# A fused transformer layer: gate values moved to another engine, and the first steps put in another order

**Profiler page.** The page is one execution under the profiler, slowest core; times in us unless marked ns, Lnnn a source line. Parts: engine busy times, 40 slices in busy tenths (PEclk is TensorE's granted clock), DMA queues, the critical chain, the costliest instruction groups (busy, mean ns, idle before and its releaser), DMA issues.

```text
span 884.0 us, 23975 instructions
## 1 busy us (share of the span) xinstructions
PE 857.7 (97%) x6856; PEld 782.2 (88%) x6856; DVE 633.5 (72%) x2712; ACT 621.0 (70%) x2108; POOL 678.4 (77%) x881
## 2 busy tenths in 40 slices
PE   5998899999999999999999999999998999999997
PEld 4676799999899998999989999899987999999997
DVE  5888667676676766767667676676767788778875
ACT  3686787787877878778787787877876655566653
POOL 2755888888988889888898888988888276667663
PEclk9999999999999999999999999999999999999999
DMA  9701000000000000000000000000003022211111
GB/s 317 251 2 45 1 2 8 0 6 0 6 6 0 6 0 6 6 0 6 0 6 6 0 6 0 6 6 0 6 1 115 13 60 59 59 54 44 52 46 42
DMA packets 20159, 27.63 MB, mean 31 GB/s; under 512 B 2240, under 2 KB 16320, under 8 KB 19616
## 3 DMA queue, kind: packets, MB, share of 16 engines
q1 hardware_dynamic: 19040, 26.81, 9.7%
q10 hardware_dynamic: 1056, 0.41, 0.2%
q0 software_dynamic: 32, 0.03, 0.1%
HBM read 22.99 MB, written 4.26 MB: 31 GB/s over the span
## 4 chain that ended last, share of the span: by engine, by line
PE 86%; DVE 5%; POOL 4%; issue 2%; ACT 1%; ACTq 0%; POOLq 0%; DVEq 0%
PE bank L588 18%; PE bank L616 10%; PE bank L447 10%; PE bank L448 10%; PE bank L449 9%; PE bank L599 9%; PE bank L567 3%; PE bank L573 3%; PE bank L574 3%; PE bank L568 3%; PE bank L569 3%; PE bank L485 2%; POOL probs L1550 1%; POOL rms_r L1515 1%; PE bank L669 1%
## 5 line engine op out<-in xcount | busy, mean ns | idle before, releaser
L1550 POOL TENSOR_TENSOR probs<-probs,row_inv 128x256 f32<-128x256 f32 (+1 forms) x256 | 209.8, 840 | 30.6 <-DVE row_inv L961 22.9
L1332 ACT ACTIVATE probs<-scored,row_min 128x128 f32<-128x128 f32 (+1 forms) x512 | 226.1, 445 | 1.1
L1342 ACT ACTIVATE pt<-bank 128x384 f32<-128x384 f32 x128 | 62.9, 492 | 117.8 <-PE bank L599 117.8
L933 DVE CUSTOM_DVE_ANT_0 scored<-bank,mask_pad 128x128 f32<-128x128 f32 x256 | 73.4, 287 | 99.3 <-issue 88.7
L1538 POOL TENSOR_TENSOR query<-pe_rot,pe_cos 64x256 f32<-64x256 f32 x128 | 92.8, 725 | 32.1 <-ACT query L1322 26.8
L588 PE MATMUL bank<-key_t,query 128*128 (+2 forms) x512 | 108.6, 335 | 1.7 <-POOL query L1540 1.5
L935 DVE CUSTOM_DVE_ANT_0 scored<-bank,mask_pad 128x256 f32<-128x256 f32 x256 | 107.6, 420 | 0.0
L599 PE MATMUL bank<-ident,probs 128*128 128x128 f32 x768 | 105.6, 274 | 1.5 <-DVE pt L954 1.0
L599 PEld LDWEIGHTS bank<-ident,probs 128*128 128x128 f32 x768 | 90.2, 141 | 17.7 <-POOL probs L1550 5.7
L588 PE MATMUL bank<-key_sw,query 128*128 (+2 forms) x512 | 104.7, 327 | 0.0
L1535 POOL TENSOR_TENSOR pe_rot<-pe_rot,rope 128x256 f32<-128x256 f32 x128 | 93.9, 734 | 9.9 <-DVE pe_rot L946 7.2
(11 more groups left out here) (163 smaller groups left out, 2682.2 us busy)
## 6 DMA issues: line engine op xcount, KB each, us to landing
mod_h<-mod_rows SPq DMA_DIRECT2D x16, 256.0 KB, 3.5
out_x<-f_out SPq DMA_DIRECT2D x15, 256.0 KB, 2.1
x_sb<-in_L_attn_hidden_states SPq DMA_DIRECT2D x3, 1024.0 KB, 15.7
mod_g<-mod_rows SPq DMA_DIRECT2D x16, 128.0 KB, 2.9
gate_a<-mod_rows SPq DMA_DIRECT2D x16, 128.0 KB, 2.9
qn_t<-in_L_ffn_w SPq DMA_DIRECT2D x2, 1024.0 KB, 7.7
wqn_nat<-in_wqn_rows SPq DMA_DIRECT2D x1, 1536.0 KB, 14.2
wmod_late<-in_L_wmod SPq DMA_DIRECT2D x1, 1024.0 KB, 12.2
```

The source lines that it names most:

```text
L1332: last = a(probs[:, p % 2, j, c], scored[:, p % 2, j, c], ACT.Exp, scale=-1.0, bias=row_min[:, p % 2, n:n + 1], accum_out=row_sum[:, p % 2 ...
L1550: last = g.tensor_tensor(part, part, inv[:, :, t:t + 1].broadcast_to([P, 2, n]), ALU.mult)
```

**Timings so far.**

- median of 3 runs: 886.65 us
- profiled execution: 885.55 us, span 884.0 us
- PE (TensorE) busy: 857.7 us, 97%
- DVE (VectorE) busy: 633.5 us, 72%
- ACT (ScalarE) busy: 621.0 us, 70%
- POOL (GpSimd) busy: 678.4 us, 77%
- granted TensorE clock: full in every slice
- chain that ended last: PE 86%, DVE 5%, POOL 4%, issue 2%, ACT 1%

**Computes.**

```python
mod = (silu(c) @ wmod).reshape(16, 6, 1, 256)
sa, ca, ga, sb, cb, gb = (mod[:, i] for i in range(6))
ga = (2 * (ga >= 0) - 1) * maximum(abs(ga), 0.25)
gb = (2 * (gb >= 0) - 1) * maximum(abs(gb), 0.25)
h = layernorm(x) * (1 + ca) + sa
x = x + ga * attention(h)      # q, kv projections, rmsnorm, rope, causal softmax, wo
h = layernorm(x) * (1 + cb) + sb
x = x + gb * ffn(h)            # router sigmoid, gelu(h @ w1 + b1) @ w2 + b2
```

**Change tried.** The two gate functions leave VectorE; GpSimd makes the gates in seven parts in steps 4, 5, 6, 8, 9, 10 and 11 of the loop. TensorE projects batch 0 before it turns batch 1. ScalarE runs an exponential on a dummy column, which brings its table, and the exponential of c before it issues four small loads. VectorE takes half of the third group's statistics and a quarter of the fourth's earlier. ScalarE copies the first latent rows one step of its queue earlier. `gate_sign` and `gate_abs` serve as scratch for the new parts.

```diff
@@ -223,6 +223,7 @@
         kv_scaled = sem("kv_scaled")
         vec_step = sem("vec_step")
         pool_step = sem("pool_step")
+        warm_set = sem("warm_set")
         exp_c = sem("exp_c")
         silu_done = sem("silu_done")
         s_modt = sem("s_modt")
@@ -685,9 +686,9 @@
                 up_part(0, g)
 
             turn_x(0)
-            turn_x(1)
             project_x(0, 0)
             project_x(0, 1)
+            turn_x(1)
             for b in range(B - 1):
                 if b + 2 < B:
                     turn_x(b + 2)
@@ -786,6 +787,7 @@
                 v.memset(spare[:, carried[0]:carried[0] + 1], 0.0)
 
 
+            v.memset(warm[:, :], 0.0).then_inc(warm_set, 1)
             v.memset(q_lo1[KW1:P, :].bitcast(F32), 0.0)
             dve.wait_ge(ld_c, 16)
             dve.wait_ge(exp_c, 1)
@@ -890,25 +892,6 @@
 
                 dve.wait_ge(s_mod, n + 1)
                 v.tensor_copy(mod_nat[:, n * 512:n * 512 + 512], bank[7][0:B, :]).then_inc(s_mod_sb, 1)
-
-            def gate_sizes():
-
-                dve.wait_ge(s_mod_sb, 2)
-                for n, part in enumerate((0, 3)):
-                    g = mod_nat[:, part * D:part * D + D]
-                    v.tensor_scalar(gate_sign[:, 0, n * D:n * D + D], g, 0.0, 2.0, ALU.is_ge, ALU.mult)
-                    last = v.scalar_tensor_tensor(out=gate_sign[:, 1, n * D:n * D + D], in0=g, scalar=-1.0, in1=g,
-                                                  op0=ALU.mult, op1=ALU.max)
-                link(last)
-
-            def gates():
-
-                link(v.tensor_scalar_max(gate_abs[:, :], gate_sign[:, 1, :], 0.25))
-                for n, part in enumerate((0, 3)):
-                    v.scalar_tensor_tensor(out=mod_out[:, part * D:part * D + D], in0=gate_sign[:, 0, n * D:n * D + D],
-                                           scalar=-1.0, in1=gate_abs[:, n * D:n * D + D], op0=ALU.add, op1=ALU.mult)
-                v.tensor_scalar_add(mod_out[:, D:2 * D], mod_nat[:, 2 * D:3 * D], 1.0)
-                v.tensor_copy(mod_out[:, 2 * D:3 * D], mod_nat[:, D:2 * D]).then_inc(mod_out_done, 1)
 
             def split_q(b, part):
 
@@ -1071,9 +1054,11 @@
             v.tensor_copy(mod_t[:, 0:2 * B], bank[7][:, 0:2 * B])
             v.tensor_scalar_add(mod_t[:, 2 * B:4 * B], bank[7][:, 2 * B:4 * B], 1.0).then_inc(mod_t_done, 1)
             statistics(1)
+            statistics(2, 0, 2)
             shift(1)
             normed(1)
-            statistics(2)
+            statistics(2, 1, 2)
+            statistics(3, 0, 4)
             shift(2)
             normed(2)
             for b in range(B):
@@ -1091,7 +1076,8 @@
                 if b in (1, 2):
                     modulation(b - 1)
                 if b == 0:
-                    statistics(3)
+                    for part in range(1, 4):
+                        statistics(3, part, 4)
                 if b in (2, 3):
                     statistics(4, b - 2, 2)
                 if b in (6, 7):
@@ -1101,10 +1087,6 @@
                 if 10 <= b < 14:
                     pe_low(b - 10)
                 rows(b)
-                if b == 11:
-                    gate_sizes()
-                if b == 12:
-                    gates()
             keep_k(B - 2)
             rotate(0, 1)
             base = step[0]
@@ -1227,12 +1209,14 @@
             n0, n1 = GROUPS[0]
             act.dma_start(x_sb[:, n0 * D:n1 * D].rearrange("p (n d) -> p n d", d=D),
                           x.rearrange("b (t p) d -> p (b t) d", p=P)[:, n0:n1, :]).then_inc(ld_x[0], 16)
+            act.wait_ge(warm_set, 1)
+            a(warm[:, :], warm[:, :], ACT.Exp)
+            act.wait_ge(ld_c, 16)
+            a(exp_t[:, :], c_t[:, :], ACT.Exp, scale=-1.0).then_inc(exp_c, 1)
             act.dma_start(rope_tok[:, :, :], rope_tokens.rearrange("(t p) n -> p t n", p=P)).then_inc(ld_small, 16)
             act.dma_start(qw[:, 0:1], q_norm_w[0:P].rearrange("(p a) -> p a", a=1)).then_inc(ld_small, 16)
             act.dma_start(qw[0:KW1, 1:2], q_norm_w[P:QL].rearrange("(p a) -> p a", a=1)).then_inc(ld_small, 16)
             act.dma_start(kw_col[:, :], kw_both.rearrange("(p a) -> p a", a=1)).then_inc(ld_small, 16)
-            act.wait_ge(ld_c, 16)
-            a(exp_t[:, :], c_t[:, :], ACT.Exp, scale=-1.0).then_inc(exp_c, 1)
 
             def modulated(n):
 
@@ -1414,6 +1398,8 @@
                 squares(b + 1, 0)
                 squares(b + 1, 1)
                 absorb(b)
+                if b == B - 2:
+                    latent_rows(0, 0)
                 if b >= 1:
                     keep_q(b - 1)
                 if 9 <= b < 13:
@@ -1422,7 +1408,6 @@
                     round_q(0, b - 5)
                 if b in (7, 8):
                     swap_key(0, b - 7)
-            latent_rows(0, 0)
             keep_q(B - 2)
             keep_latent(0)
             attention(0, first=True)
@@ -1526,7 +1511,31 @@
                     last = g.tensor_tensor(dst, runs(kr_cos[:, s, t, :]), runs(kr_sin[:, s, t, :]), ALU.add)
                 last.then_inc(p_norm, 1)
 
-            base_u = B + 1
+            def limited_gates(part):
+
+                raw = mod_nat[:, :].rearrange("b (n d) -> b n d", d=D)
+                lim = mod_out[:, :].rearrange("b (n d) -> b n d", d=D)
+                up, down = [gate_sign[:, n, :].rearrange("b (n d) -> b n d", d=D) for n in range(2)]
+                side = gate_abs[:, :].rearrange("b (n d) -> b n d", d=D)
+                if part == 0:
+                    pool.wait_ge(s_mod_sb, 2)
+                    link(g.tensor_scalar(up, raw[:, 0::3, :], 0.25, None, ALU.max))
+                    link(g.tensor_scalar(down, raw[:, 0::3, :], -0.25, None, ALU.min))
+                if part == 1:
+                    link(g.tensor_scalar(side, raw[:, 0::3, :], 0.0, None, ALU.is_ge))
+                if part == 2:
+                    link(g.tensor_tensor(up, up, side, ALU.mult))
+                if part == 3:
+                    link(g.tensor_scalar(side, raw[:, 0::3, :], 0.0, None, ALU.is_lt))
+                if part == 4:
+                    link(g.tensor_tensor(down, down, side, ALU.mult))
+                if part == 5:
+                    link(g.tensor_tensor(lim[:, 0::3, :], up, down, ALU.add))
+                if part == 6:
+                    g.tensor_scalar(lim[:, 1, :], raw[:, 2, :], 1.0, None, ALU.add)
+                    g.tensor_copy(lim[:, 2, :], raw[:, 1, :]).then_inc(mod_out_done, 1)
+
+            base_u = B + 1 + 7
 
             def finish_rope(b, p):
 
@@ -1616,6 +1625,8 @@
                 finish_keys(b)
                 if b in (3, 7):
                     token_rstd(3 + (b + 1) // 4)
+                if b in (4, 5, 6, 8, 9, 10, 11):
+                    limited_gates((4, 5, 6, 8, 9, 10, 11).index(b))
             attention(0, first=True)
             with pool.Fori(1, B - 1) as b:
                 attention(b)
```

**Outcome.** New time over old: 0.9964, so close to no change.

The changed kernel takes 883.31 us (median of 6 runs, 882.53 to 883.84), against 886.61 us for the kernel before: a ratio of 0.9964, 95% interval 0.9951 to 0.9976. It is 3.3 us faster, with an interval of 2.1 to 4.3 us.

What follows compares the result with a forecast made beforehand. Ahead of attention a loop across all engines was taken as the bound, from attention on a full TensorE. Front 1.7 plus gates 1.3 minus GpSimd 0.8 gave 2.2 us off 886.65: 884.4 us, range 882.4 to 886.7.

Steps and rivals of the forecast that it cites:

- the first 90 us: Stretch ahead of attention: whatever it gains is handed through to the end, as TensorE is full from attention on.
- the front: Start of the kernel: earlier table load, earlier statistics and batch 0 projected before batch 1 is turned, 1.7 us in all.
- The gates' return: End of folding: gates leaving VectorE, where the last projection stands 1.38 us for its rows, give 1.3 us back.
- The charge for GpSimd: Seven gate groups on GpSimd, the first with two operations, the last in a short step: 0.8 us charged.
- one root late: Slower case: GpSimd's operations delay root and rows by about half a microsecond each, 888.0 us; chance of slower 0.09.
- The table load: At the start, loaded before c arrives, it moves silu and the first statistics by 1.0 to 1.2 us.
- batch 0's projection, put ahead: At the start, batch 0 projected before batch 1 is turned; with the earlier statistics it adds an estimated 0.6 us.
- the early statistics: In the front, statistics pulled into VectorE's waits for the root; with batch 0's earlier projection, an estimated 0.6 us.
- The latent rows: Pulling them forward on ScalarE gives nothing, as ScalarE is barely held up there.

**Why the prediction held, and which of its terms did not.**

The predicted 884.4 us lies 1.1 us above the measured 883.31 us, and the direction was right. So was the step that the first 90 us hand their gain through to the end: of 2.57 us at attention's first matmul, 2.3 us are left in the span. But the sum had the wrong main part. It gave the front 1.7 us and the gates 0.5 us net (1.3 us back, 0.8 us charged for GpSimd); the runs give 1.15 and 2.0 us. The two errors have opposite signs, and that the total came out this close is in part luck.

**The main cause.** The kernel is faster because the gates left VectorE's steps 11 and 12. Moved alone, they make the kernel 2.0 us faster (884.35 against 886.34 us); put back on VectorE, with the rest of the change in place, they leave only 1.15 us of the gain (885.19 us). In those steps VectorE was 9.84 of 10 us busy from 70 to 80 us before and 8.13 us after, and the projections two steps on wait for its rows. From 20 to 110 us TensorE's projections waited 2.4 us for these rows before, 0.3 us after, 1.9 us with the gates back and 0.3 us with the gates alone moved.

**The gates' return was sized too small.** The prediction counted 1.3 us, from the single wait of 1.38 us ahead of the last projection. The trace shows three places between the turn of batch 13 and the last projection: the turn of batch 15 came 0.47 us sooner against batch 13's, the projection behind it 0.51 us sooner, the last projection 1.17 us sooner; together 2.15 us. The first of them was not VectorE's rows at all. Before, TensorE waited there for GpSimd's keys:

```profile
73.36 1.27 POOL L1515 TENSOR_TENSOR rms_r<-rms_var,half_neg 128x4 f32<-128x4 f32 x1
...
74.85 1.04 POOL L1526 TENSOR_TENSOR keys<-kr_cos,kr_sin 128x64 f32<-128x64 f32 x2
74.89 0.82 DVE L886 SCALAR_TENSOR_TENSOR wq_hl<-wqp_t,qw,wq_hl 64x512 fp32r<-64x512 f32 x1
...
75.94 0.44 PE L507 MATMUL bank<-ident,keys 128*128 128x128 f32 x2 [0.25 <-POOL keys L1526]
```

The keys took 1.04 us beside a split of weights that stood behind the gates in VectorE's queue, and 0.60 us in that step after; the root ahead of them, which began beside the gates, took 1.27 us, then 1.02 us.

**The charge for GpSimd was wrong.** The prediction took off 0.8 us because the first group has two operations and the last falls into a short step. The operations did cost a little more than the estimate of 1.4 us (1.27 to 1.72 us over 512 elements, 3.1 us for the first group), and cost nothing in time: the lead was 0.44 us at batch 4 and 0.43 us at batch 13. GpSimd's wait for squares fell from 21.8 to 9.7 us, by about the 12.3 us that its work grew. The first group did make one root late, as feared: it began at 46.27 us where the lead would have put it at 45.73 us. But VectorE still began those rows with the full lead (49.55 us, 49.98 us before), since other work stands ahead of them in its queue. The last group held a root too: its squares had ended at 75.60 us, GpSimd took them up at 76.14 us, and the root was there at 77.45 us; but VectorE was at other work until 77.41 us.

**The front brought less than its 1.7 us, as far as the runs tell.** Everything in the change but the gates gives 1.15 us (885.19 against 886.34 us); the interval of 0.5 to 2.2 us does not exclude 1.7. The table load alone gives 0.7 us (885.29 against 886.02 us, not clear of none), where 1.0 to 1.2 us were counted. The load of c landed later in the profiled run than was counted (exponential at 5.18 us for 4.65 us; 4.60 to 5.18 us from run to run), so TensorE began 0.70 us sooner. The step that failed is that batch 0's projection, put ahead, would save time: batch 1 is now turned behind it, at 16.51 us in place of 14.40, and the next projection needs batch 1. With the old order put back the kernel takes 883.29 us, the same. The trace shows one thing more that ate the lead: batch 0's projection took 4.57 us, where it took 3.36 us before, and when batch 1 was projected 0.43 us of the lead was left. What the early statistics are worth by themselves was not tried.

**The latent rows** gave nothing, as predicted: ScalarE copies them 0.04 us after VectorE's rotation ends (83.37 us) and TensorE waits 1.21 us for them, as it waited 1.20 us before. This was read from the two traces and not tried alone.

**Is it GpSimd, or the step?** With the gates on VectorE in steps 3, 4 and 5 the kernel took 883.96 us. So the step matters most. GpSimd came out ahead by 0.65 us, which the intervals don't make sure; the trace shows why it could be: in step 3 VectorE's gates hold up a split of weights, and TensorE stands 0.96 us ahead of the matmul that waits for it.

The Trainium skill, GPSIMD Engine Reference, section 4.1 Engine selection, sends elementwise work to VectorE, with GpSimd about twice as slow on two inputs and roughly at line rate on one. Here a one-input operation over 512 elements took 1.49 to 1.53 us on GpSimd, between its two-input ones of that size (1.27, 1.72 and 1.72 us), and a maximum of the same size 0.40 us on VectorE: the measurement decides, and the work still belonged on GpSimd, because its time lay in a wait.

**What to carry to other kernels.**

Look for the step in which an engine's queue has no room, not for the engine's share over the span: VectorE was 72% busy, and 3 us of side work cost 2 us of time only because it stood in two short steps. Side work that nobody waits for goes in front of a wait that ends on another engine, in pieces that fit that wait, even on an engine that takes nearly four times as long for it (1.49 us for 0.40). And putting one batch ahead of another gained nothing here, because the next step needed the batch that was put behind.

**What the runs showed of the hardware.**

The projection of a batch, eight matmuls of 128x320, took 2.32 to 2.39 us in every later batch, and for batch 0 it took 3.36, 3.94, 4.57, 4.63, 4.47, 4.04 and 3.88 us in the seven profiled runs; the first two, before and with the gates alone moved, have the same instructions up to there. Single matmuls took up to 0.90 us and later 0.43 us. The granted clock in these stretches is given as 1.00, so the rows of the clock don't show the reason; TensorE stood for 1.1 us or more shortly before in every one. The Trainium skill, TensorE: Matmul & The Clock Gate, section What's actually happening, has the engine at half its clock by default until activity releases it, which would give such a factor of two; that it is the reason here no run shows. The durations differ by up to 1.3 us, more than the table load was worth, so one trace can't size the front.

The table load took 1.28 us wherever it stood. The Trainium skill, ScalarE: Activation LUTs, section What ACT_TABLE_LOAD costs, gives about 1283 ns for the load, and the trace agrees; it adds a drain of about 1380 ns for every switch to a different set. No drain shows here, neither at the first load (the next activation at 3.05 us, 0.01 us behind 1.76 + 1.28) nor at the switch to the table of the feed-forward part, and the measurement decides:

```profile
684.94 0.60 ACT L1341 ACTIVATE o_hi<-bank 128x512 fp32r<-128x512 f32 x1 [1.63 <-PE bank L617]
685.55 1.28 ACT L1424 ACT_TABLE_LOAD   x1
686.85 0.20 ACT L1424 ACTIVATE warm<-half_neg 128x1 f32<-128x1 f32 x1
```
